# Group-norm and binary 3x3 convolution with a residual: a sixth pair by row products, and the last rows of five pairs added in swapped copies

**Profile.** The page is one execution under the profiler, slowest core; times in us unless marked ns, Lnnn a source line. Parts: engine busy times, 40 slices in busy tenths (PEclk is TensorE's granted clock), DMA queues, the critical chain, the costliest instruction groups (busy, mean ns, idle before and its releaser), DMA issues.

```text
span 199.4 us, 10035 instructions
## 1 busy us (share of the span) xinstructions
PE 191.1 (96%) x4482; PEld 168.4 (84%) x4482; DVE 164.6 (83%) x355; ACT 149.8 (75%) x142; POOL 166.9 (84%) x85
## 2 busy tenths in 40 slices
PE   1989999999999999999999999999999999999993
PEld 0478888979859898988999988899998999889992
DVE  2699999996999997689999768999877899806764
ACT  3175999799999279899908989890998999598000
POOL 1019786999999999999999997989999799999800
PEclk9999999999999999999999999999999999999999
DMA  6978886872687898878668795887868787736554
GB/s 219 357 245 283 293 276 195 295 226 84 266 256 288 284 345 290 300 263 296 251 202 328 263 325 233 248 343 251 336 235 302 280 278 289 302 117 239 219 194 164
DMA packets 18698, 52.17 MB, mean 262 GB/s; under 512 B 2080, under 2 KB 5024, under 8 KB 18656
## 3 DMA queue, kind: packets, MB, share of 16 engines
q1 hardware_dynamic: 18656, 51.54, 73.2%
HBM read 25.84 MB, written 25.69 MB: 258 GB/s over the span
## 4 chain that ended last, share of the span: by engine, by line
PE 68%; ACT 14%; DVE 11%; DMA 3%; issue 1%; SPq 0%; DVEq 0%; ACTq 0%
PE psum L752 68%; ACT halves L436 5%; DVE stats L512 5%; ACT xnorm L430 4%; DMA xbuf<-in_x_dram 3%; ACT moved L449 3%; DVE xbuf L583 1%; DVE xbuf L569 1%; DVE own L520 1%; ACT line_halves L459 1%; ACT std L425 1%; ACT lines_norm L463 1%; DVE xbuf L593 1%; DVE halves L551 1%; DVE dev L531 0%
## 5 line engine op out<-in xcount | busy, mean ns | idle before, releaser
L752 PE MATMUL psum<-halves,w_taps 64*64 64x385 f16 (+8 forms) x4140 | 183.2, 325 | 0.7 <-DVE halves L545 0.6
L752 PEld LDWEIGHTS psum<-halves,w_taps 64*64 64x64 f16 x4140 | 156.6, 107 | 19.4 <-DVE halves L545 1.0
L340 POOL TENSOR_TENSOR halves<-xnorm,halves 128x784 f16<-128x784 f32 (+5 forms) x35 | 91.8, 2637 | 20.0 <-ACT xnorm L430 19.6
L512 DVE BATCH_NORM_STATS2 stats<-xbuf 128x6 f32<-128x448 f32 x112 | 61.0, 614 | 5.7 <-DMA xbuf<-in_x_dram 5.5
L436 ACT ACTIVATE halves<-xbuf,coef 128x784 f16<-128x784 f32 (+5 forms) x35 | 50.8, 1451 | 2.7 <-DVE coef L535 2.0
L430 ACT ACTIVATE xnorm<-xbuf,coef 128x784 f32<-128x784 f32 (+5 forms) x35 | 50.6, 1445 | 0.0
L449 ACT ACTIVATE moved<-psum 64x784 f32<-64x784 f32 (+1 forms) x30 | 25.5, 851 | 8.0 <-PE psum L752 7.5
L355 POOL TENSOR_TENSOR xbuf<-xbuf,moved 128x784 f32<-128x784 f32 (+1 forms) x15 | 29.1, 1942 | 0.8 <-ACT moved L449 0.8
L583 DVE SCALAR_TENSOR_TENSOR xbuf<-psum,xbuf 64x784 f32<-64x784 f32 (+1 forms) x30 | 26.2, 875 | 0.9
L569 DVE SCALAR_TENSOR_TENSOR xbuf<-psum,xbuf 128x784 f32<-128x784 f32 x20 | 19.3, 967 | 4.6 <-PE psum L752 4.6
L381 POOL TENSOR_TENSOR line_halves<-lines_norm,line_halves 128x1512 f16<-128x1512 f32 (+1 forms) x10 | 20.9, 2107 | 0.5 <-ACT lines_norm L463 0.5
(11 more groups left out here) (36 smaller groups left out, 72.1 us busy)
## 6 DMA issues: line engine op xcount, KB each, us to landing
xbuf<-in_x_dram SPq DMA_DIRECT2D x48, 448.0 KB, 4.4
out_dram<-xbuf SPq DMA_DIRECT2D x43, 392.0 KB, 4.1
xbuf<-in_x_dram SPq DMA_DIRECT2D x16, 224.0 KB, 4.4
out_dram<-xbuf SPq DMA_DIRECT2D x5, 504.0 KB, 4.1
out_dram<-xbuf SPq DMA_DIRECT2D x5, 448.0 KB, 3.3
out_dram<-xbuf SPq DMA_DIRECT2D x5, 364.0 KB, 4.1
out_dram<-xbuf SPq DMA_DIRECT2D x5, 252.0 KB, 4.1
out_dram<-xbuf SPq DMA_DIRECT2D x1, 224.0 KB, 2.0
```

What stands on the lines that cost most here:

```text
L340: nc.gpsimd.tensor_tensor(at(halves[:, k % HRING, 1, :], a, b), at(xnorm[:, k % NRING, :], a, b), at(halves[:, k % HRING, 0, :], a, b), AL ...
L512: nc.vector.bn_stats(stats[:, n, :], xbuf[:, s, n * STAT:(n + 1) * STAT]).then_inc(blocks_ready, 1)
L752: mm = pe.matmul(outs[:, :, left:right], weights, ins[:, :, left + dx:right + dx], start=first_step, stop=last_step)
```

**Timings so far.**

| | before |
|---|---|
| median of 2 runs (range) | 200.28 us (200.01 to 200.55) |
| the profiled execution's own time | 201.23 us |
| its span in the profile | 199.4 us |
| TensorE matmul busy | 191.1 us (96%) |
| VectorE / ScalarE / GpSimd busy | 164.6 / 149.8 / 166.9 us |
| granted TensorE clock, mean | 1.0 of full speed |
| bytes moved, mean rate | 52.17 MB, 262 GB/s |

**Computes.**

```python
def _L0_conv_ref(x, W):
    cw = jnp.clip(W, -BOUND, BOUND)
    bw = cw + jax.lax.stop_gradient(jnp.sign(W) - cw)
    return jax.lax.conv_general_dilated(x, bw, window_strides=(1, 1), padding=((1, 1), (1, 1)), ...)

def _gn(v, G=32, eps=1e-05):
    g = v.reshape(B_, G, C_ // G, H_, W_)
    m = jnp.mean(g, axis=(2, 3, 4), keepdims=True)
    s = jnp.var(g, axis=(2, 3, 4), keepdims=True)
    return ((g - m) / jnp.sqrt(s + eps)).reshape(v.shape)

x = x + _L0_conv_ref(_gn(x), L0_conv_W)
```

**Patch.** Six pairs instead of five are computed with products, and they are others: 2, 4, 7, 9, 12, 14 in place of 3, 6, 9, 12, 14. In pairs 3, 5, 8, 10 and 13 the second units are laid out anew: home computes rows 28 to 41, away rows 42 to 55. For these away rows x is loaded a second time with the two images exchanged between the partition halves, so VectorE adds the results there in one operation of 128 partitions, and they are stored from that buffer. ScalarE's move and GpSimd's addition are gone for these units.

```diff
--- before.py
+++ after.py
@@ -27,7 +27,8 @@
 
 
 
-WINOGRAD = (3, 6, 9, 12, 14)
+ASIDE = (3, 5, 8, 10, 13)
+WINOGRAD = (2, 4, 7, 9, 12, 14)
 
 LOW, HIGH, ALL = slice(0, 64), slice(64, 128), slice(0, 128)
 
@@ -76,6 +77,8 @@
             return [[(0, 7), (14, 7)], [(28, 7), (42, 4)], [(50, 3)]]
         if k in WINOGRAD:
             return [[(WROW + WROWS, 7), (WROW + WROWS + 7, 6)], [2, 1], [0, 3]]
+        if k in ASIDE:
+            return [[(0, 7), (14, 7)], [(28, 7), (35, 7)]]
         return [[(0, 7), (14, 7)], [(28, 7), (42, 7)]]
 
     def away_units(k):
@@ -83,6 +86,8 @@
             return [[(7, 7), (21, 7)], [(35, 7), (46, 4)], [(53, 3)]]
         if k in WINOGRAD:
             return [[(0, 8), (8, 8)], [(16, 9)]]
+        if k in ASIDE:
+            return [[(7, 7), (21, 7)], [(42, 7), (49, 7)]]
         return [[(7, 7), (21, 7)], [(35, 7), (49, 7)]]
 
     def home_before(k):
@@ -114,7 +119,7 @@
 
     def by_scalar(k, i):
 
-        return k != LAST and i == (0 if k in WINOGRAD else 1)
+        return k != LAST and k not in ASIDE and i == (0 if k in WINOGRAD else 1)
 
 
     AWAY = [(k, i) for k in range(NP) for i in range(len(away_units(k)))]
@@ -168,6 +173,7 @@
         xnorm = sb("xnorm", [128, NRING, HW], F32)
         halves = sb("halves", [128, HRING, 2, HW], F16)
         moved = sb("moved", [128, 2, 2 * 8 * W], F32)
+        aside = sb("aside", [128, 2, 2 * BN], F32)
 
         lines = sb("lines", [128, 4 * WN], F32)
         line_halves = sb("line_halves", [128, 2, 4 * WN], F16)
@@ -192,6 +198,8 @@
         loaded = [[sem(f"loaded{s}_{p}") for p in range(NPIECE)] for s in range(XRING)]
         stored = [[sem(f"stored{s}_{n}") for n in range(5)] for s in range(XRING)]
         w_loaded = sem("w_loaded")
+        aside_loaded = [sem(f"aside_loaded{n}") for n in range(2)]
+        aside_stored = [sem(f"aside_stored{n}") for n in range(2)]
         w_signed = sem("w_signed")
         ident_step = sem("ident_step")
         filler_ready = sem("filler_ready")
@@ -240,6 +248,19 @@
 
             return 16 * (k // XRING + 1)
 
+        def stored_by(k, n):
+
+            return 16 * sum(not (n == 3 and j in ASIDE) for j in range(k % XRING, k + 1, XRING))
+
+        def turn(k):
+
+            n = ASIDE.index(k)
+            return n % 2, 32 * (n // 2 + 1)
+
+        def aside_rows(t, k):
+
+            return [(here, t[image, :, 42:56, :].rearrange("c h w -> c (h w)")) for here, image in ((LOW, 2 * k + 1), (HIGH, 2 * k))]
+
         def start_load(eng, k, n):
             a, b = PIECES[n]
             eng.dma_start(at(xbuf[:, k % XRING, :], a, b), at(both(x, k), a, b)).then_inc(loaded[k % XRING][n], 16)
@@ -274,7 +295,23 @@
             def paced_store(k, n, a, b):
                 sp.wait_ge(*ended[-3])
                 store(k, n, a, b)
-                ended.append((stored[k % XRING][n], landed(k)))
+                ended.append((stored[k % XRING][n], stored_by(k, n)))
+
+            def load_aside(k):
+                slot, by = turn(k)
+                sp.wait_ge(*ended[-3])
+                if by > 32:
+                    sp.wait_ge(aside_stored[slot], by - 32)
+                for here, rows in aside_rows(x, k):
+                    sp.dma_start(aside[here, slot, :], rows).then_inc(aside_loaded[slot], 16)
+                ended.append((aside_loaded[slot], by))
+
+            def store_aside(k):
+                slot, by = turn(k)
+                sp.wait_ge(*ended[-3])
+                for here, rows in aside_rows(out, k):
+                    sp.dma_start(rows, aside[here, slot, :]).then_inc(aside_stored[slot], 16)
+                ended.append((aside_stored[slot], by))
 
             def store_unit(k, i):
                 if k in WINOGRAD:
@@ -292,7 +329,10 @@
                 sp.wait_ge(home_done, home_before(k) + i + 1)
                 wait_away(k, i)
                 paced_store(k, 2 * i, 28 * i, 28 * i + 14)
-                paced_store(k, 2 * i + 1, 28 * i + 14, 28 * i + 28)
+                if k in ASIDE and i:
+                    store_aside(k)
+                else:
+                    paced_store(k, 2 * i + 1, 28 * i + 14, 28 * i + 28)
 
             for n in range(NPIECE):
                 load(2, n)
@@ -301,7 +341,7 @@
                 if new < NP:
                     if new >= XRING:
                         for n in range(4):
-                            sp.wait_ge(stored[new % XRING][n], landed(new - XRING))
+                            sp.wait_ge(stored[new % XRING][n], stored_by(new - XRING, n))
                     if k:
                         sp.wait_ge(away_conv, away_blocks_before(k))
                     load(new, 0)
@@ -311,6 +351,8 @@
                     sp.wait_ge(away_conv, away_blocks_before(k) + 2)
                     load(new, 2)
                     load(new, 3)
+                if k + 1 in ASIDE:
+                    load_aside(k + 1)
                 if k >= 1:
                     store_unit(k - 1, 1)
                 if k != LAST:
@@ -322,7 +364,10 @@
                 store(LAST, n, first, first + rows)
             for k in range(NP - XRING, NP):
                 for n in range(4):
-                    sp.wait_ge(stored[k % XRING][n], landed(k))
+                    sp.wait_ge(stored[k % XRING][n], stored_by(k, n))
+            for k in ASIDE[-2:]:
+                slot, by = turn(k)
+                sp.wait_ge(aside_stored[slot], by)
 
             sp.wait_ge(stored[LAST % XRING][4], 16)
 
@@ -392,14 +437,14 @@
 
             for k in range(NP):
 
-                if k >= 2 and k - 2 not in WINOGRAD and k != WINOGRAD[0]:
+                if k >= 2 and by_scalar(k - 2, 1) and k != WINOGRAD[0]:
                     add_away(k - 2, 1)
                 for c in range(len(chunks(k))):
                     if (k, c) == (LAST, 1):
                         add_away(k - 1, 0)
                     if (k, c) != (0, 0):
                         lo(k, c)
-                if k >= 2 and k - 2 not in WINOGRAD and k == WINOGRAD[0]:
+                if k >= 2 and by_scalar(k - 2, 1) and k == WINOGRAD[0]:
 
                     add_away(k - 2, 1)
                 if k == 0:
@@ -478,7 +523,7 @@
                 w_copy(n)
             for k in range(NP):
 
-                if k >= 2 and k - 2 not in WINOGRAD:
+                if k >= 2 and by_scalar(k - 2, 1):
                     move_away(k - 2, 1)
                 act.wait_ge(coef_ready, coefs_by(k))
                 if k >= HRING:
@@ -565,7 +610,10 @@
                     add_rows(k, bank, first, rows)
                     add_rows(k, bank + 1, second, fewer).then_inc(home_done, 1)
                     return
-                both_rows = at(xbuf[:, k % XRING, :], 28 * i, 28 * i + 28).rearrange("p (n m) -> p n m", m=2 * BN)[:, :, 0:BN]
+                if k in ASIDE and i:
+                    both_rows = at(xbuf[:, k % XRING, :], 28, 42).rearrange("p (n m) -> p n m", m=BN)
+                else:
+                    both_rows = at(xbuf[:, k % XRING, :], 28 * i, 28 * i + 28).rearrange("p (n m) -> p n m", m=2 * BN)[:, :, 0:BN]
                 nc.vector.scalar_tensor_tensor(both_rows, psum[:, bank:bank + 2, 0:BN], 1.0 / SCALE, both_rows,
                                                ALU.mult, ALU.add).then_inc(home_done, 1)
 
@@ -583,6 +631,17 @@
                     nc.vector.scalar_tensor_tensor(part[here], made[there], 1.0 / SCALE,
                                                    part[here], ALU.mult, ALU.add).then_inc(away_done, 1)
 
+            def add_aside(k):
+
+                u = away_before(k) + 1
+                bank = 4 + 2 * (u % 2)
+                slot, by = turn(k)
+                dve.wait_ge(away_conv, away_blocks_before(k, 2))
+                dve.wait_ge(aside_loaded[slot], by)
+                part = aside[:, slot, :].rearrange("p (n m) -> p n m", m=BN)
+                nc.vector.scalar_tensor_tensor(part, psum[:, bank:bank + 2, 0:BN], 1.0 / SCALE, part,
+                                               ALU.mult, ALU.add).then_inc(away_done, 2)
+
             def add_last(n, home, away):
 
                 dve.wait_ge(home_conv, home_blocks_before(LAST) + n + 1)
@@ -634,6 +693,8 @@
                     scale(k + 1)
                 if k >= 1 and k - 1 not in WINOGRAD:
                     add_home(k - 1, 1)
+                    if k - 1 in ASIDE:
+                        add_aside(k - 1)
                 if k - 1 in WINOGRAD:
                     add_outer(k - 1)
                     add_away(k - 1, 1)
```

**Predicted.** The prediction took TensorE to bound the kernel, busy 191.1 of 199.4 us. It summed 200.3 + 3.8 (early shift) - 1.3 (sixth pair) = 202.8 and said 202.5 us, range 199.6 to 204.8.

**Outcome.** The edit cost 3.1% of the run time.

The changed kernel took 206.95 us (median of 11 runs, 204.97 to 209.53) beside 200.23 us (10 runs, 199.88 to 200.89): a ratio of 1.0309, 95% interval 1.0273 to 1.0344, so 6.2 us slower by the ratio (losses and gains in us below are ratios too, times the median before, unless a trace is named). The profiled execution took 207.33 us, with a span of 205.6 us (before: 201.23 and 199.4). The runs of the changed kernel lie 4.6 us apart, those before 1.0 us (in later sets of runs those before lay 1.9 to 3.9 us apart). Ratios here leave disturbed runs out, medians and ranges do not.

The account below looks back on a forecast made before the run.

Parts of the forecast that it names:

- both chains: At the start, ScalarE's and GpSimd's work on the early products ends late and TensorE waits; 3.8 us in all.
- ScalarE's move of pair 2's away rows: At the start, ScalarE ends this 1.85 us move near 49.6 us, while TensorE wants the bank for pair 3 near 47.4.
- GpSimd's remainder of pair 4: At the start, GpSimd ends this 4.6 us operation at 64.4 us; TensorE wants it by 60.6 on the old schedule.
- The wait for the move: Before pair 3, TensorE waits 2.2 us for ScalarE to free a bank.
- The early shift: By pair 4, TensorE is 3.8 us behind the old schedule, of which the 2.2 us wait is part.
- the second load moves 2 MB on top of 52 MB: Over the whole run, added traffic and VectorE's 7.6 us of added work should not hold TensorE long.
- the 1.3 us of the sixth pair: On TensorE, a sixth pair with products saves 3,024 columns, a gain of 1.3 us.
- GpSimd's lead comes back: After the start, five lighter pairs, each with 1.85 us less GpSimd work, restore the lead.

**Why the prediction was wrong.**

The kernel went from 200.23 to 206.95 us. The forecast was 202.5 us, 199.6 to 204.8, with 0.15 for slower by over 2%. The direction was right, the size was not.

**The main cause.** A load of x lands late in a queue of transfers that had no room left, and TensorE stands still for it near 160 us; with it goes a smaller loss at the start. In the profiled execution TensorE began the products of pair 12 at 157.38 us (156.40 before) and those of pair 14 at 183.91 us (178.75 before). So 4.2 of the 6.2 us were lost between them; 1.0 us had been lost before, and 1.0 us came behind the last addition. Between them the load of pair 14 landed late, VectorE's statistics of it held up the addition that frees TensorE's bank, TensorE lacked 2.3 us of work, and its clock, which fell behind that, took about 1.7 us more. The fall of the clock isn't in every execution; one at full clock still took 206.36 us.

What each part of the change costs is shown by runs put in order; the intervals of the three ratios used (1.0100, 1.0177, 1.0309) don't overlap. With its first products in pair 2 instead of 3, and nothing else, the kernel before took 202.70 us, 2.0 us more. The changed kernel without its second loads of x took 203.73 us, 3.5 us more; so the sixth pair, the new places of the others, and the additions and stores of the swapped rows, which that run adds together, cost 1.5 us. The second loads cost the last 2.6 us; the same ten loads put unused into the kernel before took it to 203.18 us, 2.1 us more. How the 1.5 us divide, no run tells. Nor do the loads alone make the late wait: without them TensorE still waited 1.5 us for the same addition in the execution profiled, and with only the first products moved to pair 2 it didn't wait there at all.

Two runs keep this from being a sum that holds everywhere. With pair 2 computed directly, so that the first of five pairs with products is pair 4, the changed kernel took 200.96 us, ratio 1.0009: all of the loss gone, extra loads and all. With five such pairs at their old places, the first in pair 3, and the swapped copies, four runs took 204.49 to 210.11 us. So as many loads go without a clear cost in one layout and with a loss of about 4 us or more in another. That a better start gives the loads of x a lead, which absorbs the added ones, is a reading that fits both; no run measures that lead.

**Right in kind, too large in size: both chains make TensorE wait at the start.** The forecast had ScalarE's move of pair 2's away rows end near 49.6 us and GpSimd's remainder of pair 4 at 64.4 us (its terms add up to 64.55), and TensorE wait for both. They ended at 48.00 and 62.70 us, and TensorE went on at 48.05 and 62.76. Both engines had begun pair 2 some 1.5 us earlier in that execution, and TensorE its first matmul 0.9 us earlier. The wait for the move was called 2.2 us and was 0.5: TensorE came late itself, having waited in pair 2 and at its end 0.9 us for GpSimd and 1.4 us for VectorE's additions, for which the forecast had no term. The early shift, called 3.8 us, was about 3 us in the trace.

**Wrong: "the second load moves 2 MB on top of 52 MB, and VectorE gains about 7.6 us of work on 164.6; neither should hold TensorE long".** This step failed. It set the bytes against those of the whole run, when the question was whether the queue had room in the stretch where it set the pace of loads. Between 85 and 160 us it waited before the change only for its own transfers, and its mean rate from 64 to 160 us was 280 GB/s before and 281 after. VectorE's waits for loads of x went from 5.5 to 9.5 us. As VectorE takes statistics and frees TensorE's banks in one fixed order, a late load can reach TensorE at once: it waited 2.8 us before a weight load. VectorE's own work grew by 6.9 us (171.5 beside 164.6); no run takes that alone away.

That the clock fell after the stop agrees with a remark of the Trainium skill, Perfetto Trace Analysis, section Matmul Optimizations, that "it's important that matmuls execute back-to-back in batches"; the number here is a granted clock of 0.50 from 164 to 166 us, behind 2 us in which TensorE was busy for 0.10.

**Not borne out: the 1.3 us of the sixth pair as a gain that stays.** With six such pairs, none before pair 4, and as many extra loads, the kernel took 204.60 us (ratio 1.0224), where five took 200.96. One reading is that a shorter pair of TensorE counts only while TensorE is what the rest waits for, and that here it took the slack that kept late loads harmless. It isn't shown: that run also puts the pairs closer together and moves the swapped copies, and its four runs lie 4.8 us apart.

**Right with a condition: GpSimd's lead comes back.** After pair 4 TensorE waited for GpSimd nowhere. But the engine that stopped TensorE later was VectorE, behind a load, and no step had asked for that.

**Open.** The kernel itself starts a transfer only when the third before it has landed. From 40 to 46 us, behind a pause, the changed kernel's queue moved 357 GB/s, against 281 in the mean from 64 to 160 us. No run allowed more transfers at once, so whether this rule or the memory sets the 280 GB/s isn't known. Why cutting the extra loads to one row each gave 206.62 us, while leaving them out gave 203.73 us, would fit a price by transfer and its turn in the queue rather than by bytes, but isn't settled: the 4 runs of the first lie 5.3 us apart, and its interval (1.0170 to 1.0340) reaches into that of the second. And taking away the longest early hold of the queue (8.4 us on one pair's stores) left 206.16 us, since a hole opened one step later (51 GB/s from 40 to 46 us); the kernel before had such a hold too, of 7.3 us. So the share of that hole is not known.

**What to carry to other kernels.**

Before adding transfers, don't look at the mean busy share of the DMA engines, but at what the queue itself waits for in the steady stretch: where it waits only for its own transfers, it has no room under its own pacing, however idle it seems (0.80 here), and each added transfer makes later loads later. Work moved to the first tiles must be priced together with what is added later: here ten more loads went without a clear loss with the first products in pair 4, and cost 2.1 us alone with the first in pair 3. Where one engine both consumes loads and frees another's buffers in a fixed order, a late load is a late buffer.

**What the hardware showed beyond what was expected.**

- Ten loads of 200.7 KB that no engine reads cost 2.1 us (ratio 1.0107; medians 203.18 and 200.58 us), with the mean rate from 64 to 160 us unchanged at 280 GB/s.
- In the changed kernel's profiled execution TensorE had hardly a matmul for over 2 us (busy 0.10 of the 2 us from 160 to 162). About 1 us after it went on, the granted clock fell to 0.50 for about 3.4 us, and was full again behind it. With the second loads left out, a stop of 1.5 us at the same place was followed by no such fall.
